# Expert matmuls with byte addresses in registers, fused register additions, and waits on the matmul

### What does this kernel compute?

```python
logits = x @ router_w
expert_idx = jnp.argmax(logits, axis=-1)
xs = x * sigmoid(max(logits))[:, None]
for e in range(8):
    m = (expert_idx == e)[:, None]
    xe = jnp.where(m, xs, 0.0)
    h = silu(xe @ gate_w[e]) * (xe @ up_w[e])
    out = out + jnp.where(m, h @ down_w[e], 0.0)
shared = silu(x @ shared_gate_w) * (x @ shared_up_w) @ shared_down_w
```

### Which lines change?

Before, each matmul's address came from an addition into a fresh register (`bass.ds(offs[w], 256)`). Now 23 registers hold whole byte addresses; after the matmuls of a chunk they are moved to the next chunk's buffer by additions that each cover up to six registers in one instruction. The offset that VectorE computes is in bytes (512 instead of 256 per expert). Waits for a chunk (except a slice's first) and for a free bank are attached to the matmul. The slices no longer are blocks of their own with branches between them.

```diff
@@ -28,6 +29,7 @@
 NPC = len(PCL)
 K = 1024
 SB0 = 16512
+ADR0 = 20
 
 
+
+    fused = itertools.count(4000000)
+
+    def fused_add(t, regs, delta):
+
+        n = len(regs)
+        word = [251, 16] + [0] * 10 + [2 ** n - 1, 4 * n]
+        for _, number in regs:
+            word += [1, 8, number, number] + list(struct.pack("<i", delta))
+        acc = [mybir.RegisterAccess(regref=r.name, dtype=I32) for r, _ in regs]
+        t.add_instruction(mybir.InstFusedRegOps(
+            name=f"I-{next(fused)}", engine=mybir.EngineType.PE, isa_opcode=251, op_name="FusedRegOps",
+            verify=False, instr=word + [0] * (64 - len(word)), ins=acc, outs=acc,
+            regops=[mybir.InstRegisterAlu(
+                name=f"I-{next(fused)}", engine=mybir.EngineType.PE, op=ALU.add, is_64bit=False,
+                ins=[x, mybir.ImmediateValue(dtype=I32, value=delta)], outs=[x]) for x in acc]))
 
     def pe_prog(t):
...
@@ -579,18 +597,23 @@
 
 
         t.wait_ge(dv_srt, SRT_END)
-        regs = [t.alloc_register(f"ew{w}") for w in range(NW)]
-        t.load(regs, woff[0:1, 0:NW])
-
-        offs = []
-        for w in range(NW):
-            offs.append(t.snap(regs[w], min_val=0, max_val=(NE - 1) * 256))
-            t.free_register(regs[w])
-            t.to_reg(offs[w] * 2)
-        for w in range(NW):
-            t.free_register(t.to_reg(offs[w]))
-
-
+        adr = [t.alloc_register(f"adr{w}", reg_id=ADR0 + w) for w in range(NW)]
+        t.load(adr, woff[0:1, 0:NW])
+
+        def cols(w, c):
+
+            base = SB0 + choff[c % 24] * K
+            at_ = bass.RuntimeValue.of_register_unchecked(
+                adr[w], min_val=base, max_val=base + (NE - 1) * 512,
+                guaranteed_mod_val=0, out_of_modulus=128)
+            return bass.AP(ch[c % 24], (at_ - base) // 2, [[2048, 128], [1, 256]])
+
+        def advance(ws, delta):
+
+            for i in range(0, len(ws), 6):
+                fused_add(t, [(adr[w], ADR0 + w) for w in ws[i:i + 6]], delta)
+
+        advance(range(NW), SB0 + choff[0] * K)
 
         def htrans(gq):
 
@@ -606,23 +629,28 @@
         def half(j, p, lhs):
 
             ws = range(12) if p == 0 else range(12, NW)
+            def step(c, upto):
+
+                if upto < 384:
+                    advance(ws, (choff[upto % 24] - choff[c % 24]) * K)
+
             def mm(k, i):
                 c, w = 16 * j + k, ws[i]
-                if p == 0 and i == 0:
+                o = (i % 2) * 256
+                if p == 0 and i == 0 and k == 0:
                     t.wait_ge(s_ch[c % 24], 16 * (c // 24 + 1))
-                if k == 0 and i % 2 == 0:
-                    if j < 16:
-                        t.wait_ge(dv_h, 64 + max(12 * j + 6 * p - 6 + i // 2 + 1, 0))
-                    elif j == 16 and p == 0:
-                        t.wait_ge(dv_h, 64 + 12 * 15 + 6 + i // 2 + 1)
-                    else:
-                        t.wait_ge(ac_y, 12 * (j - 16) + 6 * p - 6 + i // 2 + 1)
-                o = (i % 2) * 256
-                m = t.matmul(pb[i // 2][:, o:o + 256], lhs(w, k),
-                             ch[c % 24][:, bass.ds(offs[w], 256)],
+                m = t.matmul(pb[i // 2][:, o:o + 256], lhs(w, k), cols(w, c),
                              start=k == 0 and i % 2 == 0, stop=k == 15,
                              skip_group_check=True)
-                t.free_register(t.to_reg(offs[w] * 2 + (SB0 + choff[c % 24] * K)))
+                if p == 0 and i == 0 and k > 0:
+                    m._wait_ge(s_ch[c % 24], 16 * (c // 24 + 1))
+                elif k == 0 and i % 2 == 0:
+                    if j < 16:
+                        m._wait_ge(dv_h, 64 + max(12 * j + 6 * p - 6 + i // 2 + 1, 0))
+                    elif j == 16 and p == 0:
+                        m._wait_ge(dv_h, 64 + 12 * 15 + 6 + i // 2 + 1)
+                    else:
+                        m._wait_ge(ac_y, 12 * (j - 16) + 6 * p - 6 + i // 2 + 1)
                 if p == 1 and w == NW - 1:
                     m.then_inc(pe_ch, 1)
                 elif k == 15 and i % 2 == 1:
@@ -631,30 +659,31 @@
             for k in range(14):
                 for i in range(len(ws)):
                     mm(k, i)
+                step(16 * j + k, 16 * j + k + 1)
                 if j < 16 or (j == 16 and p == 0):
                     gq = NG * j + 3 * p - 3 + k // 2 - 1
                     if k in (2, 4, 6) and gq >= 0:
                         htrans(gq)
 
             for i0 in range(0, len(ws), 2):
-                for k in range(14, 16):
-                    for i in range(i0, min(i0 + 2, len(ws))):
-                        mm(k, i)
+                two = ws[i0:i0 + 2]
+                for i in range(i0, i0 + len(two)):
+                    mm(14, i)
+                advance(two, (choff[(16 * j + 15) % 24] - choff[(16 * j + 14) % 24]) * K)
+                for i in range(i0, i0 + len(two)):
+                    mm(15, i)
+            step(16 * j + 15, 16 * j + 16)
 
         t.wait_ge(dv_gt, 2 * NW)
         for j in range(24):
-            t.br(f"slice{j}")
-            with nc.body(f"slice{j}", valid_engines=[mybir.EngineType.PE]):
-                if j == 16:
-                    t.wait_ge(s_hl[0], 48)
-                    t.wait_ge(ac_ht, 16 * NG - 3)
-                half(j, 0, xs_ap if j < 16 else hT_ap)
-                if j == 16:
-                    t.wait_ge(s_hl[1], 48)
-                    t.wait_ge(ac_ht, 16 * NG)
-                half(j, 1, xs_ap if j < 16 else hT_ap)
-                t.br(f"slice{j}_end")
-            nc.switch_bb(f"slice{j}_end")
+            if j == 16:
+                t.wait_ge(s_hl[0], 48)
+                t.wait_ge(ac_ht, 16 * NG - 3)
+            half(j, 0, xs_ap if j < 16 else hT_ap)
+            if j == 16:
+                t.wait_ge(s_hl[1], 48)
+                t.wait_ge(ac_ht, 16 * NG)
+            half(j, 1, xs_ap if j < 16 else hT_ap)
 
 
@@ -936,7 +965,7 @@
                 v.tensor_reduce(ewn[:, 0:NW], ap(cmp_, 368, 0, [[8, NW], [1, 8]]), AX.X,
                                 ALU.add).then_inc(dv_srt, 1)
                 v.wait_ge(dv_srt, 46)
-                v.tensor_scalar(woff[:, 0:NW], ewn[:, 0:NW], 7.0, 256.0, ALU.min,
+                v.tensor_scalar(woff[:, 0:NW], ewn[:, 0:NW], 7.0, 512.0, ALU.min,
                                 ALU.mult).then_inc(dv_srt, 1)
             hmul(u)
             if f >= 3:
```

More of the change, by code:

```diff
@@ L2 @@
 import itertools
+import struct
 import numpy as np
```

### What does the profiler show before the change?

How to read it: one execution, slowest core, us unless ns; L and a number is a source line. 1 busy time by engine, 2 the same in 40 slices (tenths; PEclk the granted TensorE clock), 3 DMA queues, 4 the chain that set the end, 5 groups by cost and what they waited for, 6 DMA issues and landing times.

```text
span 2757.3 us, 52361 instructions; the slowest of 8 cores (2729.6 to 2757.3 us)
## 1 busy us (share of the span) xinstructions
PE 2617.8 (95%) x16663; PEld 1555.7 (56%) x16814; DVE 727.9 (26%) x1472; ACT 534.1 (19%) x899; POOL 486.4 (18%) x762
## 2 busy tenths in 40 slices
PE   5999889899999999999799999999999799999998
PEld 2444334344554444444577777777777577776443
DVE  2542657564443211111001101111100000000765
ACT  0010444443443000000011111111111011110211
POOL 1000445340001011111211212111121121110100
PEclk8999999999999999999999999999999899999999
DMA  8979989487777757659999999999998999999763
GB/s 148 174 119 110 136 136 123 99 175 204 206 212 144 139 130 153 145 131 131 189 197 197 196 199 198 192 184 193 193 187 278 228 197 202 201 205 211 249 183 122
DMA packets 153963, 483.61 MB, mean 175 GB/s; under 512 B 17056, under 2 KB 70688, under 8 KB 144800
## 3 DMA queue, kind: packets, MB, share of 16 engines
q0 software_dynamic: 78080, 346.63, 71.0%
q1 hardware_dynamic: 75648, 133.63, 15.5%
HBM read 670.77 MB, written 135.56 MB: 292 GB/s over the span
## 4 chain that ended last, share of the span: by engine, by line
PE 83%; DMA 12%; SPq 2%; issue 1%; ACT 1%; DVE 1%; POOL 0%; ACTq 0%; DVEq 0%; POOLq 0%
PE pb L621 35%; PE pb L537 15%; PE pb L479 7%; PE pb L682 7%; PE pb L436 5%; PE pb L370 4%; DMA o_s<-ost 4%; PE pb L372 4%; SPq L1418 2%; DMA hT<-he_s 2%; DMA dw<-sd 2%; DMA xw<-xw 1%; DMA y_s<-yst 1%; PE pbh L602 1%; DMA ch<-pc_s 1%
## 5 line engine op out<-in xcount | busy, mean ns | idle before, releaser
L621 PE MATMUL pb<-ch,xsT 128*128 x5888 | 757.7, 271 | 18.6 <-DMA ch<-eg 11.7
L621 PEld LDWEIGHTS pb<-ch,xsT 128*128 128x128 bf16 x5888 | 563.5, 96 | 198.6 <-issue 42.4
L537 PE MATMUL pb<-x1T,sgw 128*128 128x512 bf16 x1999 | 446.0, 379 | 3.3 <-DVE pre L808 0.7
L621 PE MATMUL pb<-ch,hT 128*128 x2944 | 375.6, 273 | 29.4 <-DMA hT<-he_s 19.8
L621 PEld LDWEIGHTS pb<-ch,hT 128*128 128x128 bf16 x2944 | 285.6, 97 | 118.9 <-issue 39.2
L537 PEld LDWEIGHTS pb<-x1T,sgw 128*128 128x128 bf16 x2048 | 198.1, 98 | 230.4 <-issue 0.9
L955 DVE TENSOR_TENSOR hb<-sge,pb 128x256 bf16<-128x256 f32 x192 | 76.9, 410 | 717.4 <-ACT sge L1107 710.1
L436 PE MATMUL pb<-xT,wq 128*128 128x512 bf16 x1002 | 238.4, 389 | 1.7 <-issue 0.2
L479 PE MATMUL pb<-wo,o_t 128*128 128x512 bf16 x963 | 219.4, 379 | 6.4 <-DMA wo<-wo 3.2
L1283 POOL DMA_DIRECT2D ch<-eg x192 | 101.6, 530 | 608.8 <-PE pb L621 553.6
L682 PE MATMUL pb<-dw,hsb 128*128 128x512 bf16 x878 | 192.6, 379 | 0.9
(11 more groups left out here) (145 smaller groups left out, 2058.7 us busy)
## 6 DMA issues: line engine op xcount, KB each, us to landing
ch<-eg POOLq DMA_DIRECT2D x192, 512.0 KB, 22.2
ch<-pc_s POOLq DMA_DIRECT2D x118, 512.0 KB, 22.4
ch<-ed POOLq DMA_DIRECT2D x74, 512.0 KB, 18.2
pc_s<-eg POOLq DMA_DIRECT2D x64, 512.0 KB, 14.3
pc_s<-ed POOLq DMA_DIRECT2D x54, 512.0 KB
xres<-xt SPq DMA_DIRECT2D x16, 1024.0 KB, 7.8
out<-outb SPq DMA_DIRECT2D x16, 1024.0 KB, 5.8
y_s<-yst SPq DMA_DIRECT2D x88, 128.0 KB, 17.8
```

Of the source, the lines that this page charges most:

```text
L537: m = t.matmul(pb[2 * r + m2][:, :], sgw[(2 * f + m2) % 6][:, dc * 128:(dc + 1) * 128], x1T[tb][:, dc * 512:(dc + 1) * 512], start=dc == 0 ...
L621: m = t.matmul(pb[i // 2][:, o:o + 256], lhs(w, k), ch[c % 24][:, bass.ds(offs[w], 256)], start=k == 0 and i % 2 == 0, stop=k == 15, skip_ ...
```

### What were the times without the change?

| | us |
|---|---|
| median of 3 runs (2747.63 to 2994.32) | 2749.17 |
| span of the profiled execution, core 2 | 2757.3 |
| the eight cores in it | 2729.6 to 2757.3 |
| TensorE matmul busy | 2617.8 (95%) |
| TensorE weight load busy | 1555.7 (56%) |
| VectorE, ScalarE, GpSimd busy | 727.9, 534.1, 486.4 |
| expert matmuls (L621), first start to last start | 1325.3 to 2521.5 |

### What happened to the run time?

Change in run time: -0.81%.

| | before | after |
|---|---|---|
| median, us | 2749.17 | 2725.45 (5 runs, from 2722.16) |
| ratio, 95% interval | | 0.9919 [0.9903, 0.9936] |
| span of the profiled execution, us | 2757.3 | 2723.9 |
| its cores, us | 2729.6 to 2757.3 | 2702.3 to 2723.9 |
| TensorE matmul busy, us | 2617.8 | 2506.9 |

The kernel is 24 us faster, 0.8%; 50 us had been forecast. The profiled execution of before was 8 us longer than the median, so the two traces differ by 33 us and the medians by 24. In some executions of every kernel one die ran at a lower clock and took longer; ratios leave these out, as do the two times given for the kernel before with light loads, while the other times are medians of all executions.

What follows compares the result with a forecast made beforehand. The prediction took TensorE's sequencer as the limit before and DMA as the tighter bound after: TensorE alone could gain 84 us, DMA's pauses 58, of which 50 were counted, so 2749 - 50 = 2699 us, range 2662 to 2745.

Steps and rivals of the forecast that it cites:

- The instruction stream is the limit before, by a register addition ahead of each matmul: Expert stage: TensorE's sequencer sets 124 ns per matmul against 110 ns streaming; 96 ns load plus 32 ns addition makes 128.
- TensorE alone would gain 84 us: Expert stage: without a DMA limit, TensorE saves 3.5 us in each of 24 slices, 84 us.
- The 45 us allowed per slice of 48.5: A slice takes 48.5 us, 43 at 110 ns per matmul; 45 allowed because banks between two halves must be emptied.
- DMA can give 24 x 2.4 = 58 us: Expert stage: DMA's queue idles 2.4 us once per slice, 58 us over 24 slices; part is lost, 50 us counted.
- The hand-over to slice 16: Before slice 16: the 19.8 us wait for stored hidden rows grows when DMA has no pause ahead of it.
- TensorE will wait for chunks: After the change, at the forecast 2699 us, TensorE waits for chunks.
- The fused additions cost as much as six single ones, 192 ns: Two in a row behind one 110 ns matmul: 133 ns per matmul, about 80 us slower, 2829 us; chance of slower 0.06.

### Why the gain was half of the forecast

**The main cause.** The change makes TensorE 136 us faster and DMA lets 24 us of it through. This comes from light loads: every chunk of expert weights is read as a bf16 copy of 512 KB, where three of four in gate and up are otherwise read as 1 MB of f32. With them the kernel before and the kernel after stand at 0.9876 and 0.9381 of the original time; with the real loads the change brings 0.9919. In 600 us of the gate and up slices after the change DMA has a share of 1.04 and moves 198 GB/s. Moving only the waits onto the matmul, which is worth well under half as much to TensorE (55 of 134 us of the expert stage, with light loads), gave the same time with the real loads (0.9912) and 5012 instructions in those 600 us where the full change has 5016.

**The instruction stream is the limit before, by a register addition ahead of each matmul: the limit is right, the sum behind it was luck.** The step read 124 ns per matmul against 110 ns of streaming, and explained the gap by 96 ns of weight load and 32 ns of addition in a row. Without the additions and with light loads the pace is 109 ns; with light loads and the additions it stays at 124 ns although the DMA share falls to 0.51. But most weight loads with an addition before them start 112 or 113 ns after the last one, 4 ns more than without. The rest of the mean lies in single long steps: 218 ns behind a separate wait, of which a slice has 28, and 120 to 284 ns at some 45 other places of a down slice. With the additions gone and the waits still separate instructions, nearly all of these long steps vanish (352 of the 368 steps of a down slice are 109 or 110 ns), so the addition's price is mainly that it leaves the instruction stream no lead to hide them in. By the Trainium skill, "TensorE: Matmul & The Clock Gate", Back-to-back issue gap, a 256-column matmul by itself takes 262 cycles at full clock, which at 2.4 GHz makes an estimate of 109 ns; the trace agrees, at 109 or 110 ns from one weight load to the next.

**TensorE alone would gain 84 us: too small.** It measured 134 us in the stage of one core and 136 us in the time, with light loads. The 45 us allowed per slice of 48.5 was too much: with light loads the sixteen gate and up slices take 675.7 us on core 5, 42 us each. This term did not enter the forecast, since DMA was taken as the tighter one.

**DMA can give 24 x 2.4 = 58 us, its pause in every slice, of which 50 remain: this is the step that failed.** The 2.4 us were read in one gate and up slice and multiplied by all 24; the DMA share of 1.03 that was taken for the whole stage is that of one stretch of 100 us. In the sixteen gate and up slices most of that gain arrived: 32 us of 38, as the mean DMA share rose from 1.00 to 1.03. In the eight down slices 7 us came instead of 19. There the mean share was 1.00 before and went to 1.01 only (core 5). The kernel before also already waited there for hidden rows and for y stores: with light loads its down slices took 385.8 instead of 406.9 us on core 5. So DMA had less to give than the pause of one slice showed. The hand-over to slice 16, which has to reload the stored hidden rows, gave 6 us back; that loss had been named but not sized. That makes 33 us between the two traces, and 24 us between the medians of the runs.

**TensorE will wait for chunks: right in gate and up, not the whole of it in down.** There its matmuls waited 36 us (core 5) and 40 us (core 0) for banks that ScalarE could not empty, as the y stores landed late. Storing y in runs of 1 KB instead of 512 B took this wait away, waits of 28 and 26 us for chunks came in its place, and the time did not move (0.9924 against 0.9919). It was the same full DMA.

**The fused additions cost as much as six single ones, 192 ns: no.** One took 74 ns in the median, and the weight loads around it stay 109 or 110 ns apart, where the forecast had feared 133 ns. The row of the changed kernel, core 5 (min/median/max in ns):

```profile
L363 PEldq FUSED_REGOPS  x1728: 32/74/84, 1305.2 to 2468.1; - x192
```

### What carries over to other kernels?

Count what stands between two matmuls in TensorE's program. Here, with 256 columns to stream, one register addition per matmul made the instruction stream just slower than the array (113 against 109 ns), and then every separate wait showed in full: 124 ns in the mean. Look at the single steps before you explain a mean by a sum. Before you speed an engine up, take what the next resource can give from every stage separately; the pause of one slice is not the pause of all. To learn what a change is worth to its engine, make the rival resource light in both kernels and compare them: here 136 us against the 24 us that came out.

### What did the runs show of the hardware?

A chunk cast from f32 by its transfer weighs on DMA by what it reads, not by what it writes: with three of four chunks cast, a share of 1.01 to 1.04 for 194 to 198 GB/s written; with every chunk copied as bf16, a share of 0.51 for 188 GB/s, and a landing time of 6.4 us instead of 19.1 to 22.6. The single packets agree (core 5, 1600 to 1900 us): one that writes 4096 bytes takes 159 ns in the median where all chunks are copied, and 324 ns where three of four are cast from twice as many bytes.

A long wait can also cost clock. Windows of the changed kernel on core 0, at a wait for a bank in the down slices (length; busy us and instructions of PE, PEld, VectorE, ScalarE, GpSimd; granted clock, DMA share, GB/s):

```profile
2254.00:2257.00 3.00, 2.75 (x26) 2.22 (x23) 0.00 (x0) 1.20 (x3) 0.00 (x0) 1.00 1.00 248
...
2260.00:2263.00 3.00, 0.00 (x0) 0.00 (x0) 0.00 (x0) 0.00 (x0) 0.00 (x0) 0.91 1.07 185
2263.00:2266.00 3.00, 0.00 (x0) 0.00 (x0) 0.00 (x0) 0.00 (x0) 0.00 (x0) 0.50 1.04 233
2266.00:2269.00 3.00, 0.18 (x1) 0.13 (x2) 0.00 (x0) 0.82 (x2) 0.00 (x0) 0.50 1.01 167
2269.00:2272.00 3.00, 3.00 (x15) 1.86 (x14) 0.00 (x0) 0.25 (x1) 0.54 (x1) 0.50 1.05 196
2272.00:2275.00 3.00, 3.00 (x26) 2.52 (x25) 0.00 (x0) 0.00 (x0) 1.05 (x2) 0.88 1.10 313
```

No matmul ran from 2258 to 2269 us. In this wait the granted clock fell to 0.50, the lower of its two levels (1.2 GHz), and the first 3 us of work after it hold 15 matmuls instead of 30. The mean clock of the slowest core went from 0.982 to 0.974. With DMA as the limit no cost of this shows: moving the waits alone left the clock at 1.00 in the 600 us of gate and up where the full change had 0.97, and issued as many instructions. What it costs where TensorE has to catch up, no run here shows.

With light loads, separate wait instructions cost TensorE 55 us of the expert stage where its program was the limit, and 4.5 us on the same core where it was not (up to 14 us on others).
